# Weight tiles cut by output columns in the k, v and q projections, with earlier loads of weights and x

## The diff under test

AB g now holds all 16 inner blocks of one quarter of the output columns, so a group of matmuls reads one weight tile alone, and TensorE waits for that tile only. The load of AB g for the next pass waits for the groups of the last chunk that read it (four of the 16) and no longer for the whole pass. The first chunk of x of a pass is issued ahead of its weights, and each next one ahead of the matmuls of the chunk before. In the v pass the loop over output columns (dvc) becomes the outer and that over rows (tt) the inner one; its staging takes 8 slots in two tiles rather than 4 in one, and the four stores of a chunk come in its last quarter. Matmuls, bytes and copies are the same in number and size.

```diff
+    def emit_xchunk(t):
+        par = t % 2
+        if par in xcnk_free_at:
+            r.wait("gpsimd", S_["mmP1"], xcnk_free_at[par])
+        r.op("gpsimd", lambda eng, par=par, t=t: eng.dma_start(
+            C_[par][:, :], dap(xTb, t * 512, [[S, 128], [128 * S, 16], [1, 512]])),
+            [(S_["x" + str(par)], 16)])
+        x_after[t] = S_["x" + str(par)].n
+
     for p_i, (kind, wT, nchunks, dest) in enumerate(passes):
+        emit_xchunk(0)
+        w_after = {}
         for g4 in range(4):
-            if g4 == 0 and p_i > 0:
-                r.wait("gpsimd", S_["mmP1"], pass_end_mm[p_i - 1])
             wsem = S_["wA"] if g4 % 2 == 0 else S_["wAf"]
+            if p_i > 0:
+                r.wait("gpsimd", S_["mmP1"],
+                       pass_end_mm[p_i - 1] - 16 + 4 * (g4 + 1))
             r.wait("gpsimd", wsem, wsem.n)
             r.op("gpsimd", lambda eng, g4=g4, wT=wT: eng.dma_start(
                 AB[g4][:, :],
-                dap(wT, g4 * 4 * 128 * D, [[D, 128], [128 * D, 4], [1, D]])),
+                dap(wT, g4 * 512, [[D, 128], [128 * D, 16], [1, 512]])),
                 [(wsem, 16)])
-        wA_after = (S_["wA"].n, S_["wAf"].n)
+            w_after[g4] = (wsem, wsem.n)
...
         for t in range(nchunks):
             par = t % 2
...
-            r.wait("tensor", S_["wA"], wA_after[0])
-            r.wait("tensor", S_["wAf"], wA_after[1])
-            r.wait("tensor", S_["x" + str(par)], x_after)
+            if t + 1 < nchunks:
+                emit_xchunk(t + 1)
+            r.wait("tensor", S_["x" + str(par)], x_after[t])
...
                 for dk in range(16):
+                    if dk % 4 == 0:
+                        r.wait("tensor", *w_after[dk // 4])
...
-                                        A_[mc][:, dk * 128:(dk + 1) * 128],
+                                        AB[dk // 4][:, mc * 512 + (dk % 4) * 128:
+                                                    mc * 512 + (dk % 4) * 128 + 128],
...
-                for tt in range(4):
-                    vs = vslot_i % 4
-                    tt_global = t * 4 + tt
-                    for dvc in range(4):
+                for dvc in range(4):
+                    r.wait("tensor", *w_after[dvc])
+                    for tt in range(4):
+                        vs = (t % 2) * 4 + tt
+                        tt_global = t * 4 + tt
...
-                                            A_[mc][:, dvc * 512:(dvc + 1) * 512],
+                                            AB[dvc][:, mc * 512:(mc + 1) * 512],
```

More of the change, by code:

```diff
@@ L157, in build_nc @@
     passes = (("k", wkT, 8, kdram), ("v", wvT, 8, vdram), ("q", wqT, 4, qdram))
+    x_after = {}
+    def emit_xchunk(t):
[6 more added lines that the diff above has]
+        x_after[t] = S_["x" + str(par)].n
     for p_i, (kind, wT, nchunks, dest) in enumerate(passes):
+        emit_xchunk(0)
+        w_after = {}
         for g4 in range(4):
-            if g4 == 0 and p_i > 0:
-                r.wait("gpsimd", S_["mmP1"], pass_end_mm[p_i - 1])
             wsem = S_["wA"] if g4 % 2 == 0 else S_["wAf"]
+            if p_i > 0:
+                r.wait("gpsimd", S_["mmP1"],
+                       pass_end_mm[p_i - 1] - 16 + 4 * (g4 + 1))
             r.wait("gpsimd", wsem, wsem.n)
@@ L215, in build_nc @@
                             incs = [(S_["mmP1"], 1)] if mc == 15 else []
-                            r.op("tensor", lambda eng, slot=slot, mc=mc, tt=tt, dvc=dvc, par=par:
+                            r.op("tensor", lambda eng, slot=slot, mc=mc, tt=tt,
+                                 dvc=dvc, par=par:
                                  eng.matmul(pool6(slot),
-                                            C_[par][:, mc * 512 + tt * 128: mc * 512 + (tt + 1) * 128],
-                                            A_[mc][:, dvc * 512:(dvc + 1) * 512],
+                                            C_[par][:, mc * 512 + tt * 128:
+                                                    mc * 512 + (tt + 1) * 128],
+                                            AB[dvc][:, mc * 512:(mc + 1) * 512],
                                             start=(mc == 0), stop=(mc == 15)), incs)
@@ L224, in build_nc @@
                         r.op("scalar", lambda eng, slot=slot, vs=vs, dvc=dvc:
-                             eng.copy(B_[2][:, vs * 2048 + dvc * 512: vs * 2048 + (dvc + 1) * 512],
+                             eng.copy(B_[2 + vs // 4][:, (vs % 4) * 2048 + dvc * 512:
+                                                      (vs % 4) * 2048 + (dvc + 1) * 512],
                                       pool6(slot)), [(S_["evP1"], 1)])
                         g_grp += 1
[L228 to L235, removed]
+                        if dvc == 3:
+                            r.wait("sync", S_["evP1"], S_["evP1"].n)
+                            r.wait("sync", S_["sp"], S_["sp"].n)
+                            r.op("sync", lambda eng, tt_global=tt_global, vs=vs:
+                                 eng.dma_start(
+                                     vdram.ap()[tt_global * 128:(tt_global + 1) * 128, :],
+                                     B_[2 + vs // 4][:, (vs % 4) * 2048:(vs % 4 + 1) * 2048]),
+                                 [(S_["sp"], 16)])
+                            n_spills += 1
+                            stage_last_spill[("v", vs)] = n_spills
             xcnk_free_at[par] = S_["mmP1"].n
```

## The computation

```python
def attn(x, wq, wk, wv, wo):
    xq = (x @ wq.T).reshape(bsz, seqlen, H, HD)   # D = 2048, H = 16, HD = 128
    xk = (x @ wk.T).reshape(bsz, seqlen, H, HD)
    xv = (x @ wv.T).reshape(bsz, seqlen, H, HD)
    scores = jnp.einsum('bqhd,bkhd->bhqk', xq, xk)
    probs = jax.nn.softmax(scores.astype(jnp.float32), axis=-1)
    out = jnp.einsum('bhqk,bkhd->bqhd', probs, xv).reshape(bsz, seqlen, dim)
    return out @ wo.T

x = _layernorm(x + attn(x, wq, wk, wv, wo))
x = _layernorm(x + ffn(x, A, B, Wr, br))
```

## Baseline

| what | value |
|---|---|
| timed, median of 2 runs | 4793.33 us (4782.99 to 4803.66) |
| the profiled execution's own time | 4598.86 us |
| its span on the slowest core | 4597.3 us (all cores 4581.3 to 4597.3) |
| TensorE (PE) busy | 3898.9 us, 85% of the span |
| VectorE, ScalarE busy | 2271.4 us (49%), 1388.1 us (30%) |
| DMA queue of GpSimd | 88.20 MB, 13.3% of the 16 engines' span |
| chain that ended last, by engine | PE 77%, DMA 7%, VectorE 7%, issue 5%, ScalarE 2% |

### Its profile

How to read it: one execution, slowest core, us unless ns; L and a number is a source line. 1 busy time by engine, 2 the same in 40 slices (tenths; PEclk the granted TensorE clock), 3 DMA queues, 4 the chain that set the end, 5 groups by cost and what they waited for, 6 DMA issues and landing times.

```text
span 4597.3 us, 52232 instructions; the slowest of 8 cores (4581.3 to 4597.3 us)
## 1 busy us (share of the span) xinstructions
PE 3898.9 (85%) x15488; PEld 1369.0 (30%) x15488; DVE 2271.4 (49%) x4046; ACT 1388.1 (30%) x1574; POOL 182.3 (4%) x303
## 2 busy tenths in 40 slices
PE   3999579993978999999999999999999998845552
PEld 1444234441432222222222222222222223312220
DVE  0000000000017888888888888878888841154443
ACT  0111011110112444444444444444444450121110
POOL 0000000000000000000000000000000000000000
PEclk9999789996986888999898898989888889867776
DMA  7444453327320000000000000000000032320003
GB/s 111 74 74 74 98 94 74 74 58 116 74 73 10 22 2 24 24 24 6 19 24 24 24 1 24 24 24 10 15 24 24 1 55 37 55 37 1 0 1 146
DMA packets 177851, 192.34 MB, mean 42 GB/s; under 512 B 79154, under 2 KB 163250, under 8 KB 174002
## 3 DMA queue, kind: packets, MB, share of 16 engines
q0 software_dynamic: 76976, 88.20, 13.3%
q1 hardware_dynamic: 100610, 100.81, 7.0%
HBM read 218.30 MB, written 58.72 MB: 60 GB/s over the span
## 4 chain that ended last, share of the span: by engine, by line
PE 77%; DMA 7%; DVE 7%; issue 5%; ACT 2%; DVEq 0%; POOL 0%; ACTq 0%; SPq 0%; POOLq 0%
PE psB L508 10%; PE psF L330 10%; PE psA L481 6%; PE psA L474 6%; PE psC L481 6%; PE psC L474 6%; PE psB L190 5%; PE psF L190 5%; PE psC L190 5%; PE psD L626 5%; PE psC L217 3%; PE psB L217 3%; PE psF L217 3%; DVE pa L341 3%; DMA C<-xTb 3%
## 5 line engine op out<-in xcount | busy, mean ns | idle before, releaser
L341 DVE TENSOR_REDUCE pa<-psF 128x1 f32<-128x512 f32 x2048 | 1318.2, 686 | 1695.5 <-PE psF L330 1684.9
L330 PE MATMUL psF<-AB 128*128 128x512 bf16 x2048 | 726.6, 427 | 55.5 <-DVE pa L341 33.2
L458 ACT ACTIVATE AB<-psA 128x1024 bf16<-128x1024 f32 x512 | 523.8, 1023 | 708.0 <-PE psA L481 671.5
L458 ACT ACTIVATE AB<-psC 128x1024 bf16<-128x1024 f32 x512 | 523.8, 1023 | 614.5 <-PE psC L481 585.0
L508 PE MATMUL psB<-AB 128*128 128x512 bf16 x2048 | 620.2, 406 | 0.5 <-ACT AB L458 0.5
L406 DVE TENSOR_TENSOR acc<-acc,AB 128x1024 bf16<-128x1024 bf16 x768 | 526.3, 685 | 34.7 <-ACT AB L458 28.3
L474 PE MATMUL psA<-X,onesmb 1*128 1x512 bf16 x1024 | 340.3, 415 | 32.2 <-ACT obuf L431 30.2
L474 PE MATMUL psC<-X,onesmb 1*128 1x512 bf16 x1024 | 339.2, 413 | 31.0 <-ACT obuf L431 28.1
L330 PEld LDWEIGHTS psF<-AB 128*128 128x128 bf16 x2048 | 215.2, 105 | 446.8 <-issue 293.1
L481 PE MATMUL psA<-AB 128*128 128x512 bf16 x1024 | 345.9, 423 | 0.0
L481 PE MATMUL psC<-AB 128*128 128x512 bf16 x1024 | 343.2, 420 | 0.0
(11 more groups left out here) (81 smaller groups left out, 2194.2 us busy)
## 6 DMA issues: line engine op xcount, KB each, us to landing
C<-xTb POOLq DMA_DIRECT2D x20, 2048.0 KB, 24.1
kdram<-B SPq DMA_DIRECT2D x8, 2048.0 KB, 9.8
vdram<-B SPq DMA_DIRECT2D x32, 512.0 KB, 2.6
AB<-kdram SPq DMA_DIRECT2D x32, 512.0 KB, 3.8
AB<-vdram SPq DMA_DIRECT2D x32, 512.0 KB, 4.4
y<-obuf SPq DMA_DIRECT2D x16, 1024.0 KB, 3.9
AB<-wkT POOLq DMA_DIRECT2D x4, 2048.0 KB, 24.2
AB<-wvT POOLq DMA_DIRECT2D x4, 2048.0 KB, 24.5
```

The source lines that it names most:

```text
L330: r.op("tensor", lambda eng, ga=ga, qh=qh, par=par, j=j, c=c: eng.matmul(psF[:, (ga % 2) * 512:(ga % 2 + 1) * 512], qbuf(par)[:, qh * 1024 ...
L341: r.op("vector", lambda eng, ga=ga, scc=scc: eng.reduce_max(pa[:, scc:scc + 1], psF[:, (ga % 2) * 512:(ga % 2 + 1) * 512], axis=AX.X), [(S ...
L458: r.op("scalar", lambda eng, gk=gk, slot=slot: eng.activation(ring(gk), slot[:, :], AF.Exp), [(S_["exp"], 1)])
```

## Expected

TensorE sets the pace in the projections, its 228.9 us of waits on the path to the end. 151 us at v and q plus 37 at k give 188; 4793 - 188 is 4605 us, 8 times in 10 between 4550 and 4675.

## On the chip

The edit saved 3.9% of the run time.

The changed kernel takes 4424.9 us (4423.54 to 4429.14), the kernel before 4607.4 us in the same measurement (4607.30 to 4607.80): a ratio of 0.9605, 95% interval 0.959 to 0.962, or 182.5 us less. Runs of either kernel in which cores were granted less clock are slower and left out, among them the profile taken with the timing of the change (granted clock 0.824 to 0.840, against 0.879 to 0.884 in the run shown here) and, by their times of 4783 and 4804 us, the two runs of before that the prediction started from. The lines of the changed kernel come from this further run of it (4430.36 us, span 4428.8 us).

The account below looks back on a forecast made before the run.

Parts of the forecast that it names:

- The whole wait at v and q goes: At the v and q starts, tiles released a quarter chunk apart land in time, giving back 78.6 + 72.5 = 151 us.
- queued behind the four weight transfers: Ahead of k, v and q, each TensorE wait ends with a transfer of x that queued behind four weight loads; 228.9 us in all.
- The start of k saves 37 us: At k's start, x and the first weight tile lead the queue, the second landing at about 41 us, not the fifth at 77.8.
- The later tiles come in time: Later tiles come every 13.6 us and are used every 14; the last, issued at the pass's end, is needed 41 us later.
- The cut tiles' shorter runs: Cut weight tiles have shorter runs in HBM, but the same as x's; only a few us off for a late tile.
- The clock would take 137 us back: Projections without pauses get less clock: 5120 matmuls take 1240 us, not about 1103, ending at about 4742 us; within 2%, chance 0.05.

## Review

### Why the prediction was right

**The main cause.** TensorE stood still at the starts of the three projection passes, for 77.8, 78.6 and 72.5 us on the slowest core, and now does so for 43.8, 0 and 0. By the medians of the eight cores, 75.8, 76.7 and 70.4 us have become 41.1, 0 and 0, which gives 181.7 us. Two slow restarts went with the waits: the 32 matmuls behind the one at v took 9.26 us in place of 7.07, with a granted clock of 0.50 (the level of 1.2 GHz) in their first 2.5 us. Together that is the 186 us by which attention starts earlier, and the kernel became 182.5 us faster (4607.4 to 4424.9 us, ratio 0.9605).

**The gain was forecast well, the absolute time was not.** The prediction took 188 us off 4793 us and said 4605, between 4550 and 4675; measured were 182.5 us off 4607, which is 4425 us and below that range. The two runs that it started from were about 4% slower than those that the change is compared with, and the profiled execution of 4598.86 us that lay before it would have been the better base: 4607 - 188 is 4419, 6 us from what was measured. That its ratio, 0.9608, agrees with the measured 0.9605 almost to the last digit is luck in part, since the gain and the base were both too large. The 6 us by which the gain was too large are about what the slowest core's waits exceed the median of the cores (228.9 against 222.8 us).

**The whole wait at v and q goes: right.** The prediction held that tiles released a quarter of a chunk apart, each needed a quarter apart, arrive in time with x already there. The trace shows v and q starting right behind the pass before. All three parts are needed for it. With the early release taken back alone, the kernel took 4476.3 us and v and q waited 25.4 and 20.7 us; with TensorE waiting for all four tiles, 4532 us; with x issued behind the weights again, 4557 us. These losses against the changed kernel, 51, 107 and 132 us, add up to 290, more than the gain of 182.5: a pass starts with the last of its inputs, so one late input alone spoils what the others win, and the parts can't be priced one by one.

**x was the name on the wait and not its cause.** Every wait of the kernel before ended with a transfer of x, so to issue x first looks like the remedy. The kernel before with that alone became 0.6% faster (ratio 0.9936): the waits were then 76.9, 62.4 and 58.2 us and ended with the weights, 31 us less in all. The prediction was right to read "queued behind the four weight transfers" rather than the name alone.

**The start of k saves 37 us: right, 3 us too many.** It was read from the landings of the kernel before (27.65 and 41.20 us) that the second transfer in the queue is there at about 41 us. The first matmul starts at 43.84 us in place of 77.78, which saves 34; between cores it starts at 39.4 to 43.8, and the medians, 41.1 against 75.8, save 35.

**The later tiles come in time: right, but closely.** The second tile of k landed at 55.74 us, and the four groups on the first tile, 64 matmuls from 43.84 us on, were through at 58.94, 3 us later. With all four tiles waited for, v's last one landed 39.5 us after the end of k; in the changed kernel it is needed three quarters of a chunk after that end, 3 x 13.8 = 41 us. By this estimate 2 us are to spare. What makes it close: the kernel allows two weight loads in flight, so v's third and fourth go out when the first and second have landed, the fourth 2.5 us after the end of k (489.70 against 487.15 us) and not at that end, and with all four tiles waited for it took 36 us to land. At q there is more room: there the last tile landed 27.5 us after the end of v in the same run.

**The cut tiles' shorter runs: put at nothing, about 5 us for four loads.** The prediction held that the cut tiles, though read in shorter runs, load as fast as x, which has the same runs, and took nothing off for them but a few us for a late tile. The queue of GpSimd moves the same 88.20 MB in 95408 packets in place of 76976, and its share of the DMA engines' time rose from 13.3% of 4597.3 us (611 us) to 15.0% of 4428.8 (664). Where TensorE waits at the start of k for x and then four weight loads, it waits 81.6 us with cut tiles and 76.7 with uncut ones, by the medians of the cores; no core of the one run reaches those of the other. By estimate that is 1.2 us for each load. It hardly shows in the changed kernel, which waits for one weight load at that start and for none later. The Trainium skill, page "DMA: Bandwidth & Descriptors", section "Specifications", puts the smallest transfer for line rate at 512 B. A run of the cut tile is 512 values, 2048 B read and 1024 B written, and so lies above that figure; the measurement shows a loss all the same, of 5 us. Which part of the cut makes it, the runs in HBM, those in SBUF or the number of packets, is not shown.

**The clock would take 137 us back: it didn't.** The strongest case against a gain was that TensorE, without its pauses, is granted less clock, as in attention. Its 5120 matmuls of the projections would then have taken 1240 us and not 1103. The granted clock in a stretch of the k pass is 1.00 before and after, at 0.2155 us for a matmul in both.

### What to carry to other kernels

A wait named after one transfer is a wait for everything that had to land ahead of it: count the transfers queued at that moment and ask when each could have been issued. Cut a resident operand along the dimension that the outer loop walks, so that each piece is used up, released and reloaded in turn; the reload of the next phase then runs behind the last pass of this one, provided that its other input is issued ahead of it. Price the cut by itself as well: here each load took about 1 us more. When several inputs gate one start, test them by leaving one out at a time and expect the losses to add up to more than the gain.

### What was not expected of the hardware

Cutting a load of 4 MB into runs of 2048 B read and 1024 B written, in place of 8192 and 4096 B, made four loads in the same order land about 5 us later (81.6 against 76.7 us for x and the four, medians of the cores). Between two landings lay 11.5 to 14.9 us by core in the changed kernel at the start of k, and 12.0 to 13.6 us in the kernel before, where x comes behind them; so single landings are too uneven to show it.

Two weight transfers issued 13.8 us apart beside running matmuls took 28.4 us (446.50 to 474.94 us) and 29.4 us (460.30 to 489.70) from issue to landing, against 24.8 (2.84 to 27.65 us) for the first one of the idle start in the kernel before. The landings came 14.8 us apart, against 13.55 at that start. A chunk of x, issued at 432.85 us, went ahead of the two. With the early release taken back, two loads went out together at the end of k with no chunk of x just ahead of them, and the first landed after 25.1 us and the second 12.9 us later (487.12, 512.22, 525.14 us). The longer time mattered here because the kernel lets only two weight loads be in flight.
